# Expert layer of a fused GRU block: tokens instead of weights held in TensorE, tile by tile

### Which function is being tuned?

```python
# one decoder block, float32: 4 sequences of 256 tokens, D = 256
hs  = GRU over the 256 steps of x (4 rows at a time, hidden 256)      # W_ih, W_hh
x   = x + bitlinear MLP(hs)               # 256 -> 2x704 -> 256, ternary weights, int8-like activations
y   = causal depthwise convolution of x over 4 tokens, taps per sequence from cond
scores = softmax(y @ gate_w.T)            # 16 experts, the best 6 per token, weights made to sum to 1
def _swiglu(x, w13_, w2_):                # 256 -> 2x176 -> 256 (shared expert: 2x352)
    g, u = split(x @ w13_.T)
    return silu(g) * u @ w2_.T
for e in range(16):                       # every expert for every token; most weights are 0
    out = out + c[e][:, None] * _swiglu(y, w13[e], w2[e])
return x + out + _swiglu(y, sw13, sw2)
```

### Which lines change?

The experts now run per tile of 128 tokens and per unit of 176 features (the shared expert is two units of 18). TensorE holds a 128x128 block of tokens and 352 weight columns (gate and up) stream past it, six products a unit. The result has tokens in partitions, so the token's expert weight is a scalar per partition that VectorE multiplies in with the first product; the DMA and the broadcast go. For the product with `w2` the features have to be in partitions: TensorE transposes them in chunks of 128 into bT, ScalarE evicts each pair of chunks twice (rounded, and in full), and GpSimd subtracts. The sums of the output share the bank bZ with a gate of the GRU (they begin as the residual), so the matmuls into it wait until the gate of that step is read. The router runs per tile; the first experts start behind step 57. PACE goes from 1900 to 2100, the filling matmuls go, bZ's matmuls have 8 columns instead of 16, VectorE's expert products come first behind each step, and the splitting of the weights has other slots.

```diff
+NSU = SI // EI
+NU = NSU + E
+FEATURES = NU * EI
+NF = (FEATURES + P - 1) // P
+PAIRS = (NF + 1) // 2
...
-WIDTH = 512 // (RING * NC * NB)
+WIDTH, WIDTH_Z = 512 // (RING * NC * NB), 2
...
+ROUTER_AT = [STEPS * (n + 1) + TILE_AT[n].conv[-1] + 1 for n in range(TILES)]
+
+
+PACE, TAIL_PACE = 2100, 2048
+COST = {"gu": 2 * EI, "tr": 264, "hi": 560, "lo": 280}
...
-        credit += (FAT if is_fat(t) else PACE if t < T else TAIL_PACE) - attn_columns(t)
+        credit += (PACE if t < T else TAIL_PACE) - attn_columns(t)
...
+            pick = None
+            if outs:
+                kind, q, part = outs[0]
+                if done("split", q, t) and (kind == "hi" or done("low", q, t - (t < T))) and (q % PAIRS or done("result", q // PAIRS - 1, t)):
+                    pick = outs
+            if tr and not pick:
+                q = tr[0].chunk
+                n, p = divmod(q, PAIRS)
+                if done("t2", NU * n + units_in(p) - 1, t) and done("split", q - 1, t):
+                    pick = tr
+            if gu and not pick:
+                _, c, part = gu[0]
+                if t > ROUTER_AT[c // NU] + (part >= 2 * NC) and done("t2", c - 3, t):
+                    pick = gu
+            if not pick or credit < COST[pick[0].kind] // 2:
...
-        if t < T and columns < STREAM:
-            todo.append(Piece("fill", t, -(-(STREAM - columns) // 256)))
...
+        todo.sort(key=lambda piece: piece.kind in ("hi", "lo"))
...
+        q = queue["split"][0] if queue["split"] else None
+        if q is not None and scalar < 3 and done("tr", q, t) and done("o", q - 2, t) and done("low", q - 2, t):
+            at["split"][queue["split"].pop(0)] = t
...
+        room = (2.3 if t < T else 3) - attn_vector(t) - 1.1 * ((t, "vector") in PREP_AT)
+        while room > .8:
+            ready = []
+            for name, after in (("t2", "t"), ("t", "sig")):
+                for c in queue[name][:1]:
+                    if done(after, c, t + 1) and (name == "t2" or c % NU < NSU or t > ROUTER_AT[c // NU] + R_C) and \
+                            (name == "t2" or done("tr", turned(c) - 1, t)):
+                        ready.append((c, name))
...
+        out_sums = bZ[:, 256:512]
...
+                width = WIDTH_Z if g else WIDTH
...
+            def products(c, part):
+
+                n, u = divmod(c, NU)
+                if part == 0:
+                    if u == 0:
+                        e.wait_ge(S["xhi_act"], n + 1)
+                    if n == 0:
+                        prep_wait(e, PIECES.index(("w13", u)))
+                    if c >= 3:
+                        e.wait_ge(S["m_t2"], c - 2)
+                if u == 0 and part == 2 * NC:
+                    e.wait_ge(S["xlo_pool"], n + 1)
+                low, xp = ((0, xc_hi), (1, xc_hi), (0, xc_lo))[part // NC]
+                mm = e.matmul(bM[c % 3][:, 0:2 * EI], xp[:, n % 2, part % NC, :], w13s[:, W13_PLACE[u], low, part % NC, :],
+                              start=(part == 0), stop=(part == 3 * NC - 1))
+                if part == 3 * NC - 1:
+                    mm.then_inc(S["m_gu"], 1)
+
+            def transposed(q, part):
+                n, p = divmod(q, PAIRS)
+                if part == 0:
+                    e.wait_ge(S["m_t2"], NU * n + units_in(p))
+                    if q >= 1:
+                        e.wait_ge(S["m_hi"], q)
+                        e.wait_ge(S["m_full"], q)
+                o, w = chunk(2 * p + part)
+                mm = e.transpose(bT[0:w, P * part:P * part + P], act[:, o:o + w], identf[:, :])
+                if 2 * p + part == NF - 1 or part == 1:
+                    mm.then_inc(S["m_tr"], 1)
+
+            def output(kind, q, part):
+
+                n, p = divmod(q, PAIRS)
+                d = 2 * p + part
+                if kind == "hi" and part == 0:
+                    if p == 0:
+                        e.wait_ge(S["o_set"], n + 1)
+                    if n == 0:
+                        prep_wait(e, PIECES.index(("w2", p)))
+                    e.wait_ge(S["m_hi"], q + 1)
+                if kind == "lo" and part == 0:
+                    e.wait_ge(S["m_lo"], q + 1)
+                _, w = chunk(d)
+                tokens = slice(P * part, P * part + P)
+                for low in range(2 if kind == "hi" else 1):
+                    mm = e.matmul(out_sums, (actT_hi if kind == "hi" else actT_lo)[0:w, q % 2, tokens], w2s[0:w, W2_PLACE[d], low, :],
+                                  start=False, stop=False, skip_group_check=True)
+                if kind == "lo":
+                    if d == NF - 1 or part == 1:
+                        mm.then_inc(S["m_o"], 1)
...
-                if kind == "fill":
-
-                    bank, read = (bZ, "z_done") if c % 8 == 0 else (bR, "r_done")
-                    e.wait_ge(S[read], c + 1)
-                    for _ in range(part):
-                        e.matmul(bank[:, 256:512], identb[:, :], whh_hi[:, 0, 0:256], start=False, stop=False, skip_group_check=True)
...
+                        if t % 8 == 2 and t + 6 < T:
+                            e.wait_ge(S["z_set"], t // 8 + 1)
+                        e.wait_ge(S["z_done"], t + 1)
...
-                    e.activation(act_hi[:, c % 2, :], act[:, c % 3, :], ACT.Copy).then_inc(S["m_hi"], 1)
...
+            def sigmoids(t):
                 for c in chunks_at(t, "sig"):
-                    if c > 2:
-                        e.wait_ge(S["m_lo"], c - 2)
-                    e.wait_ge(S["m_u"], c + 1)
-                    e.activation(act[:, c % 3, :], bM[c % 3][:, 0:256], ACT.Sigmoid).then_inc(S["m_sig"], 1)
+                    if c >= 2:
+                        e.wait_ge(S["m_t"], c - 1)
+                    e.wait_ge(S["m_gu"], c + 1)
+                    e.activation(sgu[:, c % 2, :], bM[c % 3][:, 0:EI], ACT.Sigmoid).then_inc(S["m_sig"], 1)
+
+            def splits(t):
+
+                for q in chunks_at(t, "split"):
+                    e.wait_ge(S["m_tr"], q + 1)
+                    if q >= 2:
+                        e.wait_ge(S["m_o"], q - 1)
+                        e.wait_ge(S["m_lo"], q - 1)
+                    w = BLOCK if q % PAIRS < NF // 2 else P
+                    rows = P if w == BLOCK else FEATURES - P * (NF - 1)
+                    e.activation(actT_hi[0:rows, q % 2, 0:w], bT[0:rows, 0:w], ACT.Copy).then_inc(S["m_hi"], 1)
+                    e.activation(actT[0:rows, q % 2, 0:w], bT[0:rows, 0:w], ACT.Copy).then_inc(S["m_full"], 1)
...
+            def first(c):
+
+                n, u = divmod(c, NU)
+                e.wait_ge(S["m_sig"], c + 1)
+                if turned(c) > 0:
+                    e.wait_ge(S["m_tr"], turned(c))
+                o = EI * u % TURN
+                if u < NSU:
+                    e.tensor_tensor(act[:, o:o + EI], bM[c % 3][:, 0:EI], sgu[:, c % 2, :], ALU.mult).then_inc(S["m_t"], 1)
+                else:
+                    if u == NSU:
+                        e.wait_ge(S["r_c"], n + 1)
+                    e.scalar_tensor_tensor(act[:, o:o + EI], bM[c % 3][:, 0:EI], cw[:, n % 2, u - NSU:u - NSU + 1], sgu[:, c % 2, :],
+                                           ALU.mult, ALU.mult).then_inc(S["m_t"], 1)
+
+            def second(c):
+                o = EI * (c % NU) % TURN
+                e.wait_ge(S["m_t"], c + 1)
+                e.tensor_tensor(act[:, o:o + EI], bM[c % 3][:, EI:2 * EI], act[:, o:o + EI], ALU.mult).then_inc(S["m_t2"], 1)
...
             def experts(t):
-                for B in chunks_at(t, "result"):
-                    result(B)
+                for n in chunks_at(t, "result"):
+                    result(n)
+                behind = chunks_at(t, "t2")
+                for c in behind:
+                    if c not in chunks_at(t, "t"):
+                        second(c)
                 for c in chunks_at(t, "t"):
-                    e.wait_ge(S["m_sig"], c + 1)
-                    e.tensor_tensor(act[:, c % 3, :], bM[c % 3][:, 0:256], act[:, c % 3, :], ALU.mult).then_inc(S["m_t"], 1)
-                for c in chunks_at(t, "t2"):
-                    e.wait_ge(S["m_t"], c + 1)
-                    e.tensor_tensor(act[:, c % 3, :], bM[c % 3][:, 256:512], act[:, c % 3, :], ALU.mult).then_inc(S["m_t2"], 1)
-                for c in chunks_at(t, "a"):
-                    i = routed(c)
-                    e.wait_ge(S[f"w_in{i % WR}"], 32 * (i // WR + 1))
-                    e.wait_ge(S["m_t2"], c + 1)
-                    e.tensor_tensor(act[:, c % 3, :], act[:, c % 3, :], wt[:, i % WR, :], ALU.mult).then_inc(S["m_a"], 1)
+                    first(c)
+                    if c in behind:
+                        second(c)
...
+                experts(t)
                 for n, s in tiles_at(t):
                     attn(s, n)
-                for B, q in blocks_at(t):
-                    router(q, B)
-                experts(t)
+                for n, q in routers_at(t):
+                    router(q, n)
```

(146 more changed lines are left out.)

333 lines of the change are left out of this document (134 added, 199 removed).

### What does the profiler show before the change?

The page is one execution under the profiler, slowest core; times in us unless marked ns, Lnnn a source line. Parts: engine busy times, 40 slices in busy tenths (PEclk is TensorE's granted clock), DMA queues, the critical chain, the costliest instruction groups (busy, mean ns, idle before and its releaser), DMA issues.

```text
span 595.3 us, 25751 instructions
## 1 busy us (share of the span) xinstructions
PE 546.9 (92%) x10438; PEld 507.9 (85%) x10438; DVE 404.0 (68%) x1774; ACT 265.1 (45%) x1223; POOL 210.4 (35%) x404
## 2 busy tenths in 40 slices
PE   7899997687779999999999999999999999879996
PEld 5799886565669999999999999999999998778995
DVE  4666756657655687778777768777777676454654
ACT  4455555455433454454444544544444434222332
POOL 0344445654611243224132323241334235332332
PEclk8655555555558999999999999999999999779999
DMA  8234343232200212001101020012020111102321
GB/s 324 99 92 143 126 155 89 82 91 68 76 7 2 39 40 73 21 30 34 53 3 58 29 64 31 30 29 65 4 57 21 40 44 47 28 0 56 88 57 34
DMA packets 26791, 36.16 MB, mean 61 GB/s; under 512 B 4848, under 2 KB 19376, under 8 KB 26544
## 3 DMA queue, kind: packets, MB, share of 16 engines
q1 hardware_dynamic: 26240, 33.72, 18.9%
q10 hardware_dynamic: 432, 0.79, 0.4%
HBM read 30.63 MB, written 3.87 MB: 58 GB/s over the span
## 4 chain that ended last, share of the span: by engine, by line
PE 74%; DVE 11%; ACT 6%; issue 4%; DMA 2%; POOL 2%; SPq 1%; POOLq 0%; DVEq 0%; ACTq 0%
PE bM L627 18%; PE bR L523 15%; PE bZ L523 13%; PE bO L647 9%; PE bN L531 8%; PE bM L505 4%; DVE h L904 3%; PE bA L573 2%; DVE act L1068 2%; DVE act L1071 2%; DVE act L1076 2%; ACT h_mul L710 2%; ACT steps L713 1%; PE bO L505 1%; ACT act L784 1%
## 5 line engine op out<-in xcount | busy, mean ns | idle before, releaser
L523 PE MATMUL bR<-h,whh_hi 128*128 128x16 f16 x2048 | 149.5, 175 | 30.1 <-DVE h L904 28.1
L627 PE MATMUL bM<-xc_hi,w13s 128*128 128x256 f32 x800 | 173.4, 297 | 0.3 <-DVE act L1071 0.3
L523 PEld LDWEIGHTS bR<-h,whh_hi 128*128 128x128 f16 x2048 | 110.7, 99 | 54.7 <-DVE h L904 42.7
L1209 POOL TENSOR_TENSOR act_lo<-act,act_hi 128x256 fp32r<-128x256 f32 x100 | 74.1, 742 | 169.9 <-ACT act_hi L779 77.7
L627 PEld LDWEIGHTS bM<-xc_hi,w13s 128*128 128x128 f32 x800 | 127.7, 196 | 1.2 <-DVE act L1071 0.5
L708 ACT ACTIVATE n_mul<-bR 128x8 f32<-128x8 f32 x256 | 46.5, 182 | 168.7 <-PE bR L523 168.5
L523 PE MATMUL bZ<-h,whh_hi 128*128 128x16 f16 x2048 | 117.5, 172 | 0.0
L627 PE MATMUL bM<-xc_lo,w13s 128*128 128x256 f32 x400 | 100.7, 295 | 2.5 <-POOL xc_lo L1200 2.5
L523 PEld LDWEIGHTS bZ<-h,whh_hi 128*128 128x128 f16 x2048 | 98.6, 98 | 0.0
L904 DVE TENSOR_TENSOR_SCAN h<-h_mul,steps 128x24 f16<-128x24 f32 x256 | 58.4, 228 | 56.5 <-ACT steps L713 56.1
L884 DVE TENSOR_TENSOR_SCAN n_sum<-n_mul,bN 128x24 f32<-128x24 f32 x256 | 51.4, 201 | 55.1 <-ACT n_mul L708 51.6
(11 more groups left out here) (185 smaller groups left out, 1081.3 us busy)
## 6 DMA issues: line engine op xcount, KB each, us to landing
stage<-in_w SPq DMA_DIRECT2D x37, 256.0 KB, 2.7
wt<-c_scratch SPq DMA_DIRECT2D x80, 64.0 KB, 2.7
gi_scratch<-gis SPq DMA_DIRECT2D x7, 384.0 KB, 3.3
gi<-gi_scratch SPq DMA_DIRECT2D x7, 384.0 KB, 3.5
wt<-c_scratch SPq DMA_DIRECT2D x16, 112.0 KB, 2.8
wt<-c_scratch SPq DMA_DIRECT2D x16, 96.0 KB, 2.8
wgf<-in_wgT SPq DMA_DIRECT2D x1, 1408.0 KB, 9.9
wt<-c_scratch SPq DMA_DIRECT2D x16, 80.0 KB, 2.4
```

Of the source, the lines that this page charges most:

```text
L523: mm = e.matmul(wide(sums, slot, c), wt[:, k, g * D + c * P:g * D + (c + 1) * P], h16[:, part, 12 * k + 2:12 * k + 12:3].rearrange("p (w b ...
L627: mm = e.matmul(bM[c % 3][:, 256 * g:256 * g + 256], w13s[:, f, low, g, i % NC, :], xp[:, xb, i % NC, :], start=(i == 0), stop=(i == 5))
L1209: e.tensor_tensor(act_lo[:, c % 2, :], act[:, c % 3, :], act_hi[:, c % 2, :].bitcast(F32), ALU.subtract).then_inc(S["m_lo"], 1)
```

### How long did it take before?

| | before |
|---|---|
| time, median of 3 runs | 597.24 us (596.45 to 598.71) |
| profiled execution: its own time, its span | 597.17 us, 595.3 us |
| granted TensorE clock, mean over the span | 0.846 of full speed |
| busy: TensorE, its weight loads, VectorE, ScalarE, GpSimd | 92%, 85%, 68%, 45%, 35% |

### What was predicted before the run?

TensorE was taken to set the pace while the GRU runs with experts behind it. Early experts, products, transposes and tail summed to -22 - 5 + 22 - 6 = -11 us, hence 586 us, range 566 to 606.

### Faster or slower?

New time over old: 1.022, so slower.

The change made the kernel slower: 610.32 us (608.31 to 612.54, 4 runs) against 597.09 us for the kernel before on the same chip, a ratio of 1.022 (95% interval 1.017 to 1.027). The forecast was 586 us, with a range of 566 to 606. The profiled execution took 608.62 us, its span is 606.4 us.

A forecast was written before the change was run, and what follows sets the result against it.

The forecast's parts named there:

- TensorE's clock: Granted clock once experts begin, behind step 57 at about 115 us: expected to rise some 60 us earlier.
- Early experts: Experts behind step 57 instead of 90: 29 us of work moved into 34 steps that grow 7 us, 22 us won.
- The products: TensorE's expert products: 1,200 of 256 columns become 864 of 352, about 5 us less.
- The transposes: 200 transposes added on TensorE, up to 0.11 us each, 22 us more.
- The higher budget: Higher budget of work per step: moves work from the tail into the steps about one for one.
- The tail: Behind the last step: ends with one tile's experts, so the last tile's attention hides behind more work, some 6 us less.
- The rival named for the slower side: GRU chain: two evictions, a sigmoid and bZ's gate wait stretch 199 steps by 0.13 us, 26 us, 612 us; slower: 0.26.

### Why was the prediction wrong?

**The main cause of the slowdown is TensorE's clock.** The prediction took it that once the experts begin, the clock rises to full and stays, as it had before. It rose early, but then fell to half five times before the last step. The plan of the kernel before never gave TensorE fewer than 1,536 columns of other work behind a step once the experts had begun; the new plan does so behind 17 steps. Six of them have none at all: four while the first tile waits for its router (65 to 68), and 76 and 208, where the next products wait in the plan for VectorE's products of an earlier unit and, at 208, the last output of one tile for its low part. Two of the five falls come in or right after such empty steps (65 to 68, and 208), two behind steps with little more than half of the usual columns (127 and 174), and one, at 489 us, has no such step near it. Where a fall comes is not fixed by the plan: in the profile of the kernel with the same plan and a narrower subtraction on GpSimd three of the five come elsewhere, at 162.0 us right behind the empty step 76, and at 281.5 and 445.3 us with no such step near, and none comes behind step 208. What they cost: the 13 steps between 106 and 254 that a fall touches took 2,574 ns on average instead of 1,899, 13 x 0.675 = 8.8 us. With those 17 steps filled by 60 matmuls that compute nothing, the clock held from 127.5 us to the last step and the time was 602.7 instead of 610.3 us (1.008 instead of 1.022 of the kernel before; the intervals do not touch). That undoes more than half of the 13 us, so the thin steps are shown as the cause of the falls taken together; which step brings on which fall is not shown, and the filled kernel with the narrower subtraction still had two short falls, of 3.4 us each, at 141.1 and 182.0 us. The rule that fills them is that of the kernel before: it had found no step to fill there, and the change took it out. A full clock was assumed for every added step, and the prediction had no price for a step with little or no work behind it.

**The second term that the sum lacked is the start.** The prediction counted nothing before the first expert. The expert weights are now split in pieces of 352 columns instead of 256, GpSimd's subtraction takes 945 instead of 729 ns, and it is still under way when VectorE's scan for the new state is due. The scan then ends only after it, and step 58 began 5.7 us late. With the subtraction alone cut back to 256 columns the scans were as short as before, and steps 20 to 56 recovered 79 of 145 ns each, 2.9 us in all; where the other half comes from is open. With the clock held by filling as well the same 2.9 us came back, and the total improved by less than can be told apart (1.006 against 1.008 of the kernel before).

**Early experts: right in kind, a little too large.** Work moved forward some 33 steps was to win 22 us (29 us of work for 7 us of longer steps). By step 91 there were 94 products into the gates, 46 into the output and 16 transposes done, about 25 us of work by the spacing given below, for steps that grew by 5.6 us, the first fall of the clock included: 19 us. The plan handed out 1,422 columns a step there and not 1,860, with nothing in steps 65 to 68 and 76.

**The products: the right number, by luck.** 1,200 of 256 columns became 864 of 352, which is 307,200 and 304,128 columns. At the pace that the prediction names, 0.117 us for 256, that saves 1.4 us; its 5 us do not come out of it. Counting from one start to the next, gaps included, the products cost 139 ns each before and 187 after: 167 and 162 us, so 5 us were measured.

**The transposes: right in kind, 17 instead of 22 us.** They cost 84 ns each at full clock. That TensorE's work, and not the chain, sets the step is seen where the new state is ready. With nothing behind a step TensorE begins the next one 57 ns after VectorE's scan has ended; at full clock from step 106 on it begins 302 ns after it on average, and 219 ns before the change, since it is still at work on other things. The state itself is ready 1,597 ns after the step's first matmul, 33 ns sooner than before (1,630). One pair of lines for each: the empty step 208 and a usual step after the change, then a usual step before it (start, duration, engine):

```profile
412.79 0.21 DVE L925 TENSOR_TENSOR_SCAN h<-h_mul,steps 128x24 f16<-128x24 f32 x1 [0.16 <-ACT steps L735]
...
413.06 0.18 PE L530 MATMUL bR<-h,whh_hi 128*128 128x16 f16 x1 [0.65 <-DVE h L925]
...
310.37 0.21 DVE L925 TENSOR_TENSOR_SCAN h<-h_mul,steps 128x24 f16<-128x24 f32 x1 [0.30 <-ACT steps L735]
...
310.93 0.18 PE L530 MATMUL bR<-h,whh_hi 128*128 128x16 f16 x1
```

```profile
309.80 0.21 DVE L904 TENSOR_TENSOR_SCAN h<-h_mul,steps 128x24 f16<-128x24 f32 x1
...
310.27 0.18 PE L523 MATMUL bR<-h,whh_hi 128*128 128x16 f16 x1
```

At full clock a step is 50 ns longer than before (1,899 and 1,849 ns). With half of the transposes out of the filled kernel, a step that lost one was 63 ns shorter at full clock and a step that lost none the same, though the kernel as a whole was no faster (1.007 and 1.008 of the kernel before), with a lower clock.

**The higher budget moved nothing.** It was to move work from the tail into the steps one for one. A step at full clock from 106 on carries 1,066 columns into the gates and 548 into the output; before it was 1,124 and 574. The 200 added columns went into transposes (0.70 a step at the plan's price of 264), and the plan's price for an output product (280 for 256) took more.

**The tail: 13.9 us shorter, but not by hiding.** The forecast 6 us were to come from hiding the last tile's attention. What runs behind the last step by the spacing above is 82 instead of 97 us of work; that is the whole difference, and it is the work that had been moved forward, already counted. (Before the change the tail began at 483.6 us, not at the 488 of the prediction.)

**The rival named for the slower side landed at the right time for the wrong reason.** A chain stretched by 0.13 us a step, by two evictions on ScalarE and by waiting for bZ's gate, was to give 612 us. Steps from 106 on did grow by 0.11 us on average, about half of it through the clock, but the chain is not longer: the state is ready 33 ns sooner in the step, as said above. The evictions do not hold it up, since from step 106 on the chain's first sigmoid starts 36 to 38 ns behind bR's last matmul in every step. Nor does the gate: with the output sums in a bank whose gate is read early, the kernel took 616 us, and the steps at full clock were the same within their error.

The ledger with these sizes: -19 - 5 + 17 + 0, and +5.7 for the start and +8.8 for the clock, is +7.5 us; the span grew by 11.1, and in these terms the rest is not assigned. By stretches of the trace nothing is left over: +5.7 to step 58, +5.6 to step 90, -2.7 to step 105, then +8.8 for the clock and +7.5 for longer steps at full clock, and -13.9 behind the last step.

### What carries over to other kernels?

A plan that hands out TensorE's work has a floor as well as a ceiling: list what lies behind every step, and look for the steps with nothing, before pricing the rest, since an empty step can cost the steps after it. Where work is moved or removed on a TensorE that is near its limit, compare the granted clock of the two runs before the times: here removing transposes and removing a wait both left the kernel no faster, and the clock was lower in both. A rule that has had nothing to do, like the filling in the kernel before, may be what the next plan needs: look what it would do there before it goes. When a piece of background work gets wider, check whether it still ends before the chain's next operation on the engine beside it.

### What did the runs show of the hardware that was not expected?

VectorE's scan of 24 elements waits for a GpSimd tensor_tensor that is under way and ends about 60 ns behind it: 61 to 65 ns in 20 of the 24 scans of steps 20 to 56 that meet one. After (start, duration, engine):

```profile
65.51 0.94 POOL L1272 TENSOR_TENSOR w13s<-stage,w13s 128x352 fp32r<-128x352 f32 x1 [1.03 <-DVE wgf L960]
65.97 0.54 DVE L925 TENSOR_TENSOR_SCAN h<-h_mul,steps 128x24 f16<-128x24 f32 x1 [0.32 <-ACT steps L735]
...
67.42 0.94 POOL L1272 TENSOR_TENSOR w13s<-stage,w13s 128x352 fp32r<-128x352 f32 x1 [0.97 <-DVE wgf L962]
67.93 0.48 DVE L925 TENSOR_TENSOR_SCAN h<-h_mul,steps 128x24 f16<-128x24 f32 x1 [0.32 <-ACT steps L735]
```

and before, where a narrower one held the scan up by 0.04 us:

```profile
67.78 0.73 POOL L1225 TENSOR_TENSOR w13s<-stage,w13s 128x256 fp32r<-128x256 f32 x1 [0.97 <-DVE tg L944]
68.31 0.25 DVE L904 TENSOR_TENSOR_SCAN h<-h_mul,steps 128x24 f16<-128x24 f32 x1 [0.33 <-ACT steps L713]
```

GpSimd ends at 66.45 and 68.36 us, the scans at 66.51 and 68.41; alone, the scan takes 0.21 us. The Trainium skill ("SBUF — State Buffer", the section on the two separate sides) states that VectorE and GpSimd share a pair of ports, held by one of them for a whole instruction while the other is blocked; it counts among them a VectorE operation with two inputs in SBUF against a GpSimd operation that reads SBUF, as both do here. The trace agrees, with 0.54 against 0.21 us.

The other surprise is that taking TensorE work away made the kernel slower or left it alone. With half of the transposes out of the filled kernel, the mean clock over an execution was 0.863 to 0.894 in ten of them, against 0.897 to 0.899 in four with all of them in, though the same rule filled its steps. Which of the things that changed with it lets the clock go is not settled by these runs.
